# Running maxima moved to three PSUM banks, and message products formed in place in the PSUM buffer of the weights

### Which function is being tuned?

```python
# layer 1, for E = 206250 edges sorted by dst, N = 6250 nodes, 16 features
w_m = (efeat @ W_msg + b_msg).reshape(E, 16, 16)
w_a = (efeat @ W_attn + b_attn).reshape(E, 16, 16)
h_src = feat[src][:, :, None]
e1 = w_m * h_src
e2 = w_a * h_src
seg_max = jax.ops.segment_max(e2, dst, num_segments=N)
ex = jnp.exp(e2 - seg_max[dst])
denom = jax.ops.segment_sum(ex, dst, num_segments=N)
attn = ex / denom[dst]
ft = jax.ops.segment_sum(e1 * attn, dst, num_segments=N)
return ft.sum(axis=1)
```

### What does the change do?

The running maximum macc moves from SBUF (work) to PSUM: it takes the whole of psT, three banks of 512 elements. Since psT also holds mnew, from which ScalarE makes the old maximum mold, VectorE now waits for mold_ready before the first maximum and not behind the last. The fold of macc to one row, formerly three maxima of two operands, becomes one tensor_reduce with strided input, and one maximum with mold follows.

In messages(), the product of weights and source rows is written back to psW in place of prod. Only the second product, with the exponentials, goes to prod in SBUF. So w_free is given for both halves at once behind that second product and a drain; before, each half was given back behind its first product.

```diff
--- before.py
+++ after.py
@@ -134,11 +134,11 @@
         sl = work[0:GP, S * D:S * D + 8 * S].rearrange("p (j s) -> p j s", s=S)
         s_raw, s_n2, s_z, s_half, s_rz, s_lam, s_th, s_fac = (sl[:, j, :] for j in range(8))
         scaled = work[0:GP, S * D + 8 * S:S * D + 8 * S + S * (D + 1)].rearrange("p (s d) -> p s d", d=D + 1)
-        macc = work[0:GP, 0:BLK * IO].rearrange("p (s c) -> p s c", c=IO)
 
         def col256(j, n=1):
             return work[0:GP, BLK * IO + j * IO:BLK * IO + (j + n) * IO]
 
+        mwin = work[0:GP, 0:IO]
         mold, ratio, diff, cfac, ln_sum, inv_sum = (col256(j) for j in range(6))
 
         gath = sb("gath", [GP, 2, S, D])
@@ -208,6 +208,8 @@
         psS = ctx.enter_context(nc.psum_tensor("psS", [128, 512], F32))
         psT = ctx.enter_context(nc.psum_tensor("psT", [128, 12, 128], F32))
         loop_ps = psT[0:PN, :, :].rearrange("p a n -> p (a n)")[:, 0:C * D]
+
+        macc = psT[0:GP, :, :].rearrange("p a n -> p (a n)").rearrange("p (s c) -> p s c", c=IO)
         mnew = psT[0:GP, 8:10, :].rearrange("p a n -> p (a n)")
         psTb = psT[:, :, :].rearrange("p a n -> p (a n)").bitcast(BF16).rearrange("p (t s n) -> p t s n", t=3, n=128)
 
@@ -1315,20 +1317,21 @@
                     dve.reg_add(cum[q], cum[q], (v % GSTEP) // 4 + 1)
                     dve.wait_ge(hgath[q], i * (16 * HALF * EARLY) + 16 * HALF * EARLY)
 
-                    def times_h(dst_ap, b, s, at0, free=1):
+                    def times_h(dst_ap, b, s, at0):
                         dve.wait_ge(m["w_ready"], at0 + (s + 1))
                         hb = gath[:, q, ds(b * BLK + HALF * s, HALF), :]
-                        V.tensor_tensor(dst_ap.rearrange("p s (i o) -> p s i o", o=D),
-                                        psW[0:GP, s, 0:HALF * IO].rearrange("p (s i o) -> p s i o", i=D, o=D),
-                                        bc(hb, D), ALU.mult).then_inc(m["w_free"], free)
+                        return V.tensor_tensor(dst_ap.rearrange("p s (i o) -> p s i o", o=D),
+                                               psW[0:GP, s, 0:HALF * IO].rearrange("p (s i o) -> p s i o", i=D, o=D),
+                                               bc(hb, D), ALU.mult)
 
                     def scores(b, halves=2):
                         for s in range(halves):
-                            times_h(score[:, q, ds(b * BLK + HALF * s, HALF), :], b, s, th * 2 + b * 2, 3 - halves)
+                            times_h(score[:, q, ds(b * BLK + HALF * s, HALF), :], b, s, th * 2 + b * 2).then_inc(m["w_free"], 3 - halves)
                         V.drain()
 
                     scores(0)
                     scores(1)
+                    dve.wait_ge(m["mold_ready"], k + 1)
                     V.tensor_tensor(macc, score[:, q, 0:BLK, :], score[:, q, BLK:2 * BLK, :], ALU.max)
                     dve.wait_ge(hlate[q], dve.snap(cum[q]) * (16 * HALF))
                     dve.sem_inc(m["passed"], 1)
@@ -1339,12 +1342,9 @@
                         scores(last, 1)
                         V.tensor_tensor(macc[:, 0:HALF, :], macc[:, 0:HALF, :], score[:, q, ds(last * BLK, HALF), :], ALU.max)
                     V.drain()
-                    tt(macc[:, 0:HALF, :], macc[:, 0:HALF, :], macc[:, HALF:BLK, :], ALU.max)
-                    dve.wait_ge(m["mold_ready"], k + 1)
-                    V.tensor_tensor(macc[:, 0, :], macc[:, 0, :], macc[:, 1, :], ALU.max)
-                    V.tensor_tensor(macc[:, 2, :], macc[:, 2, :], mold, ALU.max)
+                    V.tensor_reduce(mwin, macc.rearrange("p s c -> p c s"), AX.X, ALU.max)
                     V.drain()
-                    tt(mnew, macc[:, 0, :], macc[:, 2, :], ALU.max)
+                    tt(mnew, mwin, mold, ALU.max)
                     V.tensor_tensor(diff, mold, mnew, ALU.subtract).then_inc(m["d_ready"], 1)
 
                     def from_max(b, n):
@@ -1357,13 +1357,14 @@
                         dve.wait_ge(m["q_free"], tb + b + 1)
                         par = (b % RING) * (BLK * IO)
                         for s in range(halves):
-                            times_h(prod[:, ds(par + HALF * s * IO, HALF * IO)].rearrange("p (s c) -> p s c", c=IO), b, s,
-                                    th * 2 + nh + b * 2, 3 - halves)
+                            times_h(psW[0:GP, s, 0:HALF * IO].rearrange("p (s c) -> p s c", c=IO), b, s, th * 2 + nh + b * 2)
                         V.drain().then_inc(m["h_free"], 1)
                         dve.wait_ge(m["exp_done"], tb + b + 1)
-                        pr = prod[:, ds(par, n * IO)]
-                        V.tensor_tensor(pr, pr, score[:, q, ds(b * BLK, n), :].rearrange("p s c -> p (s c)"),
+                        V.tensor_tensor(prod[:, ds(par, n * IO)].rearrange("p (h c) -> p h c", c=HALF * IO),
+                                        psW[0:GP, 0:halves, 0:HALF * IO],
+                                        score[:, q, ds(b * BLK, n), :].rearrange("p (h s) c -> p h (s c)", s=HALF),
                                         ALU.mult).then_inc(m["q_ready"], 1)
+                        V.drain().then_inc(m["w_free"], 2)
 
                     from_max(0, BLK)
                     if q:
```

### What did one profiled run look like?

One profiled execution on the slowest core, in us unless ns is written; L12 is line 12 of the kernel. 1 busy time (PEld: TensorE's weight loads), 2 busy tenths in 40 slices (PEclk: granted clock), 3 DMA queues, 4 the chain that ended last, 5 costly groups with the idle time before them and its releaser, 6 DMA issues.

```text
span 5646.3 us, 60348 instructions
## 1 busy us (share of the span) xinstructions
PE 2827.3 (50%) x13551; PEld 1970.3 (35%) x13552; DVE 3162.7 (56%) x3357; ACT 1783.6 (32%) x2364; POOL 4160.2 (74%) x3716
## 2 busy tenths in 40 slices
PE   4641111111111110101777787878777777878887
PEld 1111111111111010100555555555555555555555
DVE  4412221211111111122788888898889898998896
ACT  5654443433333332322222222222222222222222
POOL 5437777777777777777777777877888788888881
PEclk9555555555555555555888898888889898998888
DMA  8962222222121111111111111111111111111110
GB/s 280 355 212 55 50 47 47 44 50 41 41 41 41 41 41 33 38 30 36 24 31 31 31 23 32 26 29 24 31 23 25 30 23 23 23 27 20 22 23 10
DMA packets 195088, 289.43 MB, mean 51 GB/s; under 512 B 72685, under 2 KB 129532, under 8 KB 189817
## 3 DMA queue, kind: packets, MB, share of 16 engines
q1 hardware_dynamic: 71264, 216.42, 12.0%
q0 software_dynamic: 122976, 56.97, 8.9%
q10 hardware_dynamic: 818, 15.72, 0.8%
HBM read 131.06 MB, written 170.00 MB: 53 GB/s over the span
## 4 chain that ended last, share of the span: by engine, by line
POOL 33%; PE 24%; issue 16%; DVEq 12%; DVE 11%; DMA 2%; POOLq 2%; ACT 0%; ACTq 0%; SPq 0%
POOL gath L393 28%; PE psS L613 10%; PE psS L617 9%; DVEq L1362 6%; PE psW L607 4%; DVE stage L1365 3%; DVE stage L1321 3%; DVEq L1328 2%; POOL arena L348 1%; POOL info_dram L362 1%; POOL h_dram L454 1%; POOL efraw L400 1%; DVEq L1291 1%; DVEq L1321 1%; DVE work L938 1%
## 5 line engine op out<-in xcount | busy, mean ns | idle before, releaser
L393 POOL DMA_INDIRECT gath<-h_dram,hidx x1695 | 2175.5, 1283 | 536.5 <-issue 492.4
L393 POOL DMA_INDIRECT gath<-table,blkidx x1648 | 1581.7, 960 | 502.2 <-issue 501.6
L596 PE MATMUL psT<-identb,stage 128*100 128x128 bf16 x2400 | 288.2, 304 | 1929.5 <-DVEq L1176 1869.3
L617 PE MATMUL psS<-stage,ident 128*128 128x256 f32 (+1 forms) x3390 | 951.2, 436 | 230.2 <-DVE stage L1365 225.1
L596 PEld LDWEIGHTS psT<-identb,stage 128*100 128x100 bf16 x2400 | 248.0, 192 | 1970.4 <-issue 1878.9
L934 DVE TENSOR_REDUCE work<-work 128x48 f32<-128x768 f32 x50 | 47.6, 953 | 1541.2 <-ACT work L788 1541.2
L617 PEld LDWEIGHTS psS<-stage,ident 128*128 128x128 f32 x3390 | 714.8, 219 | 416.3 <-DVE stage L1365 256.0
L613 PE MATMUL psS<-arena,ident 128*128 128x256 f32 x3390 | 813.7, 381 | 0.0
L871 ACT ACTIVATE arena<-arena 128x1536 f32<-128x1536 f32 (+1 forms) x294 | 421.4, 1433 | 1239.7 <-DVE arena L1352 1239.7
L607 PE MATMUL psW<-wst,stage 100*128 100x256 bf16 x3390 | 559.3, 288 | 199.5 <-DVE arena L1321 95.3
L613 PEld LDWEIGHTS psS<-arena,ident 128*128 128x128 f32 x3390 | 606.9, 190 | 77.0 <-issue 2.2
(11 more groups left out here) (244 smaller groups left out, 2501.4 us busy)
## 6 DMA issues: line engine op xcount, KB each, us to landing
efT_ring<-arena SPq DMA_DIRECT2D x300, 200.0 KB
stage<-efT_ring SPq DMA_DIRECT2D x50, 1200.0 KB
table<-arena SPq DMA_DIRECT2D x128, 460.0 KB, 6.9
table<-stage SPq DMA_DIRECT2D x64, 460.0 KB, 7.2
gath<-h_dram,hidx POOLq DMA_INDIRECT x1695, 2.5
gath<-table,blkidx POOLq DMA_INDIRECT x1648
efp<-in_edge_attr ACTq DMA_DIRECT2D x1, 12890.6 KB, 48.7
table<-arena SPq DMA_DIRECT2D x4, 345.0 KB
```

The costliest lines, as they stand in the source:

```text
L393: pool.indirect_dma_start(out=gath[:, q, s, :], out_offset=None, in_=rows, in_offset=bass.IndirectOffsetOnAxis(ap=idx[:, q, s:s + 1].bitca ...
L596: last = nc.tensor.transpose(psTb[0:KE, t % 2, j, 0:GP], efs[:, 8 * t + j, :], identb[0:GP, 0:GP])
L617: nc.tensor.matmul(psS[0:GP, IO:2 * IO], ident[0:GP, 0:GP], prod[:, ds((b % RING) * (BLK * IO) + s * IO, IO)], start=False, stop=False)
```

### What were the times without the change?

| | |
|---|---|
| median of 3 runs | 5648.25 us (5642.86 to 5648.53) |
| profiled execution, its own time | 5647.95 us |
| span of the profile | 5646.3 us |
| busy over the span | PE 2827.3, PEld 1970.3, DVE 3162.7, ACT 1783.6, POOL 4160.2 us |
| from 2900 to 5520 us (2620 us) | DVE 2344.48, POOL 2087.14, PE 2081.70, ACT 658.34 us; granted clock of PE 0.88 |
| windows of the second layer | 50, with 294 blocks (5.9 each) |
| DVE idle from 2900 to 5600 us before L1321, ended by PE's weights | 82.2 us (scores), 72.0 us (messages) |
| DVE idle from 2330 to 2900 us before L1321, ended by a gather | 11.1 and 20.1 us |
| DVE idle from 2330 to 2900 us before L1277, ended by the index load | 55.0 us |
| GpSimd gathers from 2900 to 5600 us | 940 ns at least, 944 ns median, 2516 ns at most |
| six weight matmuls (L607) in one go, at full pace | 0.82 us |

### What did the forecast say?

VectorE was taken to set the pace in the last 2.7 ms. Terms of 0.8, 1.0, 1.0, 0.5 and -0.4 us made 2.9 a window, 145 us in all; less 15 and 20, about +110: 5760 us, 5675 to 5840.

### Did it help?

Slower: a run takes 3.8% more time than it did.

The changed kernel takes 5855.68 us (5853.25 to 5865.14), the one before 5648.39 us in the same comparison: a ratio of 1.0375, 95% interval 1.0362 to 1.0387, or 207 us more. The profiled execution has a span of 5854.1 us.

The account below looks back on a forecast made before the run.

Parts of the forecast that it names:

- the drain: Behind each block's second product: about 0.18 us a block, 1.0 us a window, of which some 0.4 us absorbed in waits.
- the reduce: In the fold of the maxima: about 2.8 us for 1536 elements against 1.94 us before, +0.8 us a window.
- the longer hold of the weights buffer: Weights buffer free only after the second product: about 1.0 us at a window's first block, 0.5 us at its last.
- keep their length: VectorE's maxima and products stay as long: 1.75 us a row with a PSUM operand, 1.76 us without.
- The gathers: GpSimd's gathers get shorter, but only the first windows wait for them (31 us): 10 to 15 us returned there.
- The 20 us taken off for overlaps: Over the whole kernel: some 20 us subtracted from the added time for overlaps the prediction couldn't see.

### Why was the prediction wrong?

The forecast was slower, 5760 us with a range of 5675 to 5840; measured were 5855.68 us, 207 us over the kernel before. The direction was right, and the place too (VectorE's message phase). Two costs were too low or missing, the drain and the gap before the product; two were too high, the reduce and the longer hold of the weights buffer, and made up for a part.

**The main cause is the drain behind each product: 125 to 129 us of the 207.** With that drain alone added to the kernel before, the time rose by 129 us (5775.71 against 5646.87); with it alone taken out of the changed kernel, it fell by 125 us (5731.02 against 5855.68).

**The step that failed: the cost of a drain.** The prediction priced it at 0.18 us a block, the lost overlap and a restart, 1.0 us a window, of which 0.4 us were to vanish in waits. With the drain alone added, the idle time behind it is 0.31 to 0.33 us after a window's first product and 0.54 to 0.77 us after the later ones, plus the lost overlap of 0.08 us. That is 133.8 us of new idle time before the subtractions, 20 us of lost overlap and 64 us before the next window's first multiplications, about 218 us in 50 windows or 4.4 us a window; 2.6 us of it reached the time, since waits for weights took up most of the rest (174.0 us before, 86.5 us with the drain alone). The failed price left out the control steps behind the drain.

What they do is in the traces. In the kernel before, the loop's steps (L1382) ran while the product of 1.76 us was under way, and the subtraction started before its end:

```profile
4023.93 1.76 DVE L1365 TENSOR_TENSOR stage<-stage,arena  x1
4025.61 1.75 DVE L1352 TENSOR_TENSOR arena<-arena,psT 128x1536 f32 x1
L1382 DVEq FUSED_REGOPS  x2: 93/99/105, 4024.0 to 4024.3; - x2
L1382 DVEq COMPARE_BRANCH  x1: 69/69/69, 4024.1 to 4024.1; - x1
```

With the drain alone added, the product ran from 4014.98 to 4016.74, the same steps (L1383 there) came behind it, and the subtraction started at 4017.38:

```profile
L1383 DVEq FUSED_REGOPS  x2: 93/93/93, 4016.8 to 4017.2; - x2
L1383 DVEq COMPARE_BRANCH  x1: 63/63/63, 4016.9 to 4016.9; - x1
```

DVEq is the sequencer, the part of VectorE that takes its instructions in order; each row has the length (least, median, greatest ns) and the start of the first and of the last. So without the drain the next steps are done while the product runs, and behind a drain they are done while VectorE stands idle. The gap grows with their number: 0.07 us with none, 0.31 us with two, 0.54 to 0.68 us with three, and 0.74 us with four, where the same drain was put behind each subtraction, before the multiplications. The kernel before already showed such a price where control steps followed a drain, before the window's first message multiplication:

```profile
4016.68 1.82 DVE L1321 TENSOR_TENSOR stage<-psW,gath 128x768 f32<-128x768 f32 x2 [0.29 <-issue]
```

The Trainium skill, in Perfetto Trace Analysis under Sequencer-only Instruction (DRAIN, etc), has a drain carried out by the sequencer itself, which is ready to fetch and decode the next instruction only afterwards. By that rule the gap grows with the control work behind a drain, and the traces agree (0.07 us with no control step behind it, 0.74 us with four).

**The step that was missing: the gap before the product.** The prediction had no term for it: its products only "keep their length". In the changed kernel a product of the loop starts 0.41 us behind them, in the window looked at, and before 0.14 us; the idle time before the products is 95.5 us in all (97.6 us without the added drain), where it was 43.1 us. The trace names what is new, a control instruction on the product's line:

```profile
L1363 DVEq FUSED_REGOPS  x244: 118/118/136, 2698.0 to 5824.9; - x122
```

There is a drain between the multiplications and the product in both kernels. Before, no control instruction stands behind that drain. In the changed kernel one does, in 244 of the 294 blocks, all but the first of each window, and there the product starts 0.28 us or more behind the multiplications. The first product of each window is in place and reads PSUM like the others, has no such instruction, and starts 0.12 us behind them. So the gap comes with the instruction, and not with the operand in PSUM or the writing in place as such. Why it is there is not shown: before, both operations wrote to the same place of prod, so it may be that the address was at hand when the drain ended, while in the changed kernel only the product writes to prod. No run took the instruction out. The drain added to the kernel before left the product's idle time at 43.0 us, so that drain doesn't cause this gap.

**The hold: right in kind, too dear in the sum.** The prediction gave the later release 1.0 us at the first block and 0.5 us at the last, 75 us less what drains would cover. Without the drain the waits before the multiplications are 36 us longer than before (257.6 against 222.0 us), 0.7 us a window, by the trace of that run. With the drain in both kernels, the changed one idles 220.1 us before the multiplications, and the kernel before with the drain alone added 198.2 us: 22 us for the hold, 0.4 us a window, as the drain's gaps use a part of the time in which TensorE makes the weights. No run has the longer hold alone.

**The reduce: wrong.** Scaled from strided reduces over SBUF (590 ns for 256 elements, 1566 ns for 816), it was to take 2.8 us; it takes 1.76 us for 1536 elements read from PSUM, so the fold got shorter by 0.1 us and not longer by 0.8. That took 45 us out of the forecast's sum and hid a part of what the drain cost. In SBUF the step costs time: a sum over neighbouring elements took 0.95 us for 768 of them, 1.2 ns each, and the sum with a step of 17 took 1.9 ns each. Whether it is the memory or the other step that spares the reduce in PSUM was not tried. The move of the maxima to PSUM with this fold, alone, gave 5639.30 against 5646.87 us.

**The gathers: right that they matter little, wrong that they would return 10 to 15 us.** The mean gather fell from 1283 to 966 ns and GpSimd's busy time from 4160.2 to 3598.9 us, but the two waits for gathers at the start are 31.1 us in all, as before (31.2). The index waits at the start of the second layer were 8 us shorter (58.5 to 50.2 us). The 20 us taken off for overlaps had no row behind them, and nothing returned them.

### What carries over to other kernels?

Price a drain by the control work that follows it (branches, dynamic addresses, register waits), not by the restart of one operation: in a loop of 5.3 us a block it left VectorE idle for 0.54 to 0.77 us and was the whole difference between a 1.5% and a 3.7% loss. How much of it reaches the time depends on the waits that are there to take it up: one drain a block cost 129 us in one place and 172 us in another. Where a release has to wait for an operation, let the operation's own completion count give it; and read the "issue" gaps that the kernel already shows behind its drains before adding one. Off the critical path even a saving of 561 us of an engine's busy time can be worth nothing.

### What did the runs show of the hardware?

- A max-reduce with strided input from PSUM (1536 elements, step 256) ran in 1.76 us, the length of a plain maximum over as many elements (1.77 us, L1340), while a strided sum over SBUF took 1.57 us for 816 elements (step 17) and one over neighbouring elements 0.95 us for 768:

```profile
L934 DVE TENSOR_REDUCE work<-work x50: 952/953/954, 390.6 to 2569.1; 128x48 f32<-128x768 f32 x50
```

- In these runs GpSimd's gathers are stretched only while VectorE reads two operands from SBUF. Before, they took 940 ns at least and 2516 ns at most, with a mean of 1283 ns, and 503 of the 1695 took over 1 us. In the changed kernel the mean is 966 ns and 49 took over 1 us: 48 of them ran beside the first maximum of a window, which still reads two score blocks from SBUF, and one beside the small maximum with the old one, whose operands both lie in SBUF too. With the maxima alone moved the mean is 1165 ns. In the run with the maxima alone moved GpSimd's timeline reads, around products that still read SBUF alone:

```profile
4014.25 0.94 POOL L394 DMA_INDIRECT gath<-h_dram,hidx  x1 [0.30 <-issue]
4015.50 2.47 POOL L394 DMA_INDIRECT gath<-h_dram,hidx  x1 [0.30 <-DVEq L1361]
4018.27 0.94 POOL L394 DMA_INDIRECT gath<-h_dram,hidx  x1 [0.30 <-issue]
```

The Trainium skill, in SBUF — State Buffer under SBUF: two separate sides, says that VectorE and GpSimd share one pair of ports as an exclusive lock, which a VectorE operation with two SBUF inputs, if it starts first, holds for its whole length against a GpSimd operation that reads SBUF. The traces agree (gathers of 2.47 against 0.94 us). They also show the holder going on at full length: the product takes 1.76 us with both operands in SBUF, beside a stretched gather, and 1.76 us with one in PSUM.
